# A second pair of norm rows, and the second encoder turn behind eight of twelve products

## The diff under test

The norm rows get a second pair of places, chosen by the parity of the stage, so that the cross stage's pair lies beside that of the self stage, and the MLP's pair takes the self stage's place. Their loads move from slot 0 of groups 14 and 30 to slot 0 of groups 10 and 26. The reduce that looks for the largest values (`look_norm`) becomes a step of its own in slot 2 of groups 11 and 27, and the rest of the scaling runs in slot 2 of groups 12 and 28. Apart from that, while the next group is a cross group, the second output row is cut after eight of its twelve matmuls, no longer after six; the turn of the encoder's second block lies at that cut.

```diff
-        norm_row = sb("norm_row", [P, 2, H])
+        norm_rows = sb("norm_row", [P, 2, 2, H])
...
+        peak_norm = sb("peak_norm", [P, 2])
...
-                sp.dma_start(norm_row[:, i], vec.rearrange("(a n) -> a n", a=1).to_broadcast([P, H])
+                sp.dma_start(norm_rows[:, st % 2, i], vec.rearrange("(a n) -> a n", a=1).to_broadcast([P, H])
                              ).then_inc(norm_in, 16)
...
+            def norm_of(g, i):
+
+                return norm_rows[:, 0 if leads(g) else int(crosses(g)), i]
...
-                        if n == 0 and isinstance(g, int) and g in (NG - 2, gN - 2):
-                            sp.wait_ge(s["xn_done"], (g + 2) * GB)
-                            load_norm(sp, CROSS if g == NG - 2 else UP)
+                        if n == 0 and isinstance(g, int) and g in (NG - 6, gN - 6):
+                            if g == gN - 6:
+                                sp.wait_ge(s["xn_done"], NG * GB)
+                            load_norm(sp, CROSS if g == NG - 6 else UP)
...
-                    def rows(g, unit, half, bank, lhs, done):
+                    def rows(g, unit, half, bank, lhs, done, cut=6):
 
                         steps = [(hx, hw, kc) for hx, hw in PASSES for kc in range(KC)]
-                        n = len(steps) // 2
-                        for k in range(half * n, half * n + n):
+                        for k in (range(cut, len(steps)) if half else range(cut)):
                             hx, hw, kc = steps[k]
                             last = nc.tensor.matmul(bank, lhs(hx, kc), weights(g, hw)[:, unit, kc],
-                                                    start=(k == 0), stop=(k == 2 * n - 1))
+                                                    start=(k == 0), stop=(k == len(steps) - 1))
...
-                        rows(g, WO, half, ps_r, lambda h, kc: cT[:, b, h, kc], "o_done")
+                        rows(g, WO, half, ps_r, lambda h, kc: cT[:, b, h, kc], "o_done",
+                             8 if b == 1 and crosses(g + 1) else 6)
...
+                    def look_norm(st):
+
+                        dve.wait_ge(norm_in, 32 * (st + 1))
+                        step(nc.vector.tensor_reduce(peak_norm[:], norm_rows[:, st % 2], AX_X, ALU.max,
+                                                     apply_absolute_value=True))
+
                     def scale_norm(st):
 
-
-                        dve.wait_ge(norm_in, 32 * (st + 1))
                         k = SX + st
-                        step(nc.vector.tensor_reduce(part[:], norm_row[:], AX_X, ALU.max, apply_absolute_value=True))
-                        step(nc.vector.tensor_tensor(big[:, k:k + 1], part[:, 0:1], part[:, 1:2], ALU.add))
+                        step(nc.vector.tensor_tensor(big[:, k:k + 1], peak_norm[:, 0:1], peak_norm[:, 1:2], ALU.add))
                         step(nc.vector.tensor_scalar(big[:, k:k + 1], big[:, k:k + 1], ROOT, None, ALU.mult))
                         powers(k, k + 1)
-                        nc.vector.tensor_scalar(norm_row[:], norm_row[:], up_by[:, k:k + 1], None, ALU.mult
+                        nc.vector.tensor_scalar(norm_rows[:, st % 2], norm_rows[:, st % 2], up_by[:, k:k + 1], None, ALU.mult
                                                 ).then_inc(norm_scaled, 1)
...
-                        if (g, n) in ((NG - 2, 3), (gN - 2, 3)):
+                        if (g, n) in ((NG - 5, 2), (gN - 5, 2)):
+                            look_norm(CROSS if g < NG else UP)
+                        if (g, n) in ((NG - 4, 2), (gN - 4, 2)):
                             scale_norm(CROSS if g < NG else UP)
```

More of the change, by code:

```diff
@@ L938, in centre @@
                         nc.vector.scalar_tensor_tensor(
-                            out=xn[:, b], in0=x_t[:, b], scalar=mv[:, b, 0:1], in1=norm_row[:, 0],
+                            out=xn[:, b], in0=x_t[:, b], scalar=mv[:, b, 0:1], in1=norm_of(g, 0),
                             op0=ALU.subtract, op1=ALU.mult).then_inc(s["centred"], 1)
@@ L947, in norm @@
                         nc.vector.scalar_tensor_tensor(
-                            out=xn[:, b], in0=xn[:, b], scalar=rstd[:, b], in1=norm_row[:, 1],
+                            out=xn[:, b], in0=xn[:, b], scalar=rstd[:, b], in1=norm_of(g, 1),
                             op0=ALU.mult, op1=ALU.add).then_inc(s["xn_done"], 1)
@@ L1209, in _ @@
                     look_self((WK,), 0)
+                    look_norm(SELF)
                     scale_norm(SELF)
@@ L1236, in norm @@
                         pool.wait_ge(s["spread_out"], at(k - 2 * GB))
-                        nc.gpsimd.tensor_tensor(xn[:, b], xn[:, b], norm_row[:, 1], ALU.add).then_inc(s["xn_done"], 1)
+                        nc.gpsimd.tensor_tensor(xn[:, b], xn[:, b], norm_of(g, 1), ALU.add).then_inc(s["xn_done"], 1)
                     def prepare_mask(g, b):
@@ L1543, in norm @@
                         nc.vector.scalar_tensor_tensor(
-                            out=xn[:, b], in0=x_t[:, b % 2], scalar=mv[:, b, 0:1], in1=norm_row[:, 0],
+                            out=xn[:, b], in0=x_t[:, b % 2], scalar=mv[:, b, 0:1], in1=norm_rows[:, 0, 0],
                             op0=ALU.subtract, op1=ALU.mult).then_inc(m["m_centred"], 1)
@@ L1548, in norm @@
                         nc.vector.scalar_tensor_tensor(
-                            out=xn[:, b], in0=xn[:, b], scalar=rstd[:, b], in1=norm_row[:, 1],
+                            out=xn[:, b], in0=xn[:, b], scalar=rstd[:, b], in1=norm_rows[:, 0, 1],
                             op0=ALU.mult, op1=ALU.add).then_inc(m["m_xn_done"], 1)
```

## What the kernel has to compute

```python
ln_out = layernorm(hidden_states, ln1_s, ln1_b)
q, k, v = jnp.split(ln_out @ w_qkv + b_qkv, 3, axis=-1)
ctx = merge_heads(attention(split_heads(q), split_heads(k), split_heads(v), ltor_mask))
x = hidden_states + ctx @ w_ao + b_ao
ln_out = layernorm(x, ln2_s, ln2_b)
q = ln_out @ w_q + b_q
k, v = jnp.split(encoder_states @ w_kv + b_kv, 2, axis=-1)
ctx = merge_heads(attention(split_heads(q), split_heads(k), split_heads(v), cross_mask))
x = x + ctx @ w_co + b_co
ln_out = layernorm(x, ln3_s, ln3_b)
return x + gelu(ln_out @ w1 + b1) @ w2 + b2
```

## The kernel as it stood

| what | value |
|---|---|
| median of 3 runs | 1749.71 us |
| lowest, highest | 1748.39, 1749.95 us |
| the profiled execution's own time | 1751.48 us |
| its span in the trace | 1749.6 us |
| granted clock of TensorE, share of full speed | 0.993 |
| TensorE busy in matmuls (PE) | 1683.1 us, 96% of the span |
| VectorE (DVE) busy | 1039.4 us, 59% |
| ScalarE (ACT) busy | 1037.2 us, 59% |
| GpSimd (POOL) busy | 658.6 us, 38% |

### Profiler output for the unedited kernel

One profiled execution on the slowest core, in us unless ns is written; L12 is line 12 of the kernel. 1 busy time (PEld: TensorE's weight loads), 2 busy tenths in 40 slices (PEclk: granted clock), 3 DMA queues, 4 the chain that ended last, 5 costly groups with the idle time before them and its releaser, 6 DMA issues. The chain is left out here.

```text
span 1749.6 us, 40378 instructions
## 1 busy us (share of the span) xinstructions
PE 1683.1 (96%) x13342; PEld 1038.2 (59%) x13342; DVE 1039.4 (59%) x3584; ACT 1037.2 (59%) x3138; POOL 658.6 (38%) x812
## 2 busy tenths in 40 slices
PE   3799999999999999999999989999999999999999
PEld 2567677776766767767677664444444444444444
DVE  6778888777776678888877773532323242424221
ACT  2578777778877878888788874432323233333332
POOL 0355656565654555655656551201010101011110
PEclk9899999999999999999999999999999999999999
DMA  5232322222231233233333313210202020202010
GB/s 159 82 117 88 102 87 88 86 77 92 95 103 55 84 119 97 101 102 100 100 103 109 97 50 109 73 66 7 71 1 72 0 72 0 72 0 72 0 48 24
DMA packets 83237, 130.31 MB, mean 74 GB/s; under 512 B 14144, under 2 KB 22336, under 8 KB 83136
## 3 DMA queue, kind: packets, MB, share of 16 engines
q1 hardware_dynamic: 83136, 129.04, 22.8%
HBM read 103.83 MB, written 25.17 MB: 74 GB/s over the span
## 5 line engine op out<-in xcount | busy, mean ns | idle before, releaser
L1252 POOL TENSOR_TENSOR a_p_s<-a_p_s,a_rcp 128x512 f32<-128x512 f32 x256 | 266.8, 1042 | 415.0 <-DVE a_rcp L890 414.7
L759 ACT ACTIVATE a_p_s<-a_t_s,a_mx 128x128 f32<-128x128 f32 x1024 | 398.8, 396 | 9.1 <-DVE a_mx L881 9.1
L1436 PE MATMUL m_ps_y<-w,m_g_r 128*128 128x512 f16 x1536 | 353.2, 379 | 0.8 <-DVE m_g_r L1521 0.8
L1422 PE MATMUL m_ps_h<-mlp_xT,w 128*128 128x512 f16 x1536 | 349.8, 379 | 1.7 <-PEq L407 1.7
L1521 DVE SCALAR_TENSOR_TENSOR m_g_r<-m_g_t,up_by,m_g_r 128x512 f16<-128x512 f32 x128 | 103.2, 807 | 407.4 <-ACT m_g_r L1494 407.1
L881 DVE CUSTOM_DVE_ANT_0 a_t_s<-a_ps_s,a_m_add 128x128 f32<-128x128 f32 x1024 | 237.3, 287 | 47.9 <-DVE a_ps_s L871 47.4
L1422 PEld LDWEIGHTS m_ps_h<-mlp_xT,w 128*128 128x128 f16 x1536 | 150.1, 98 | 181.8 <-issue 2.2
L1436 PEld LDWEIGHTS m_ps_y<-w,m_g_r 128*128 128x128 f16 x1536 | 150.2, 98 | 177.6 <-DVE m_g_r L1521 1.3
L1477 ACT ACTIVATE m_g_t<-m_ps_h,bias_cols,back 128x512 f32<-128x512 f32 x128 | 99.4, 776 | 222.6 <-PE m_ps_h L1422 222.6
L1494 ACT ACTIVATE m_g_r<-m_g_t,up_by 128x512 f16<-128x512 f32 x128 | 92.4, 722 | 188.1 <-PE m_ps_y L1436 186.3
L759 ACT ACTIVATION_READ_ACCUMULATOR a_p_s<-a_t_s,a_mx 128x1 f32 x1024 | 197.9, 193 | 0.0
(11 more groups left out here) (118 smaller groups left out, 2267.6 us busy)
## 6 DMA issues: line engine op xcount, KB each, us to landing
w_stage<-in_w SPq DMA_DIRECT2D x64, 256.0 KB, 3.3
a_x_t<-in_x SPq DMA_DIRECT2D x32, 256.0 KB, 2.6
a_res_t<-in_x SPq DMA_DIRECT2D x32, 256.0 KB, 3.0
x_after_self<-a_y_t SPq DMA_DIRECT2D x32, 256.0 KB, 2.0
w_stage<-in_ctx SPq DMA_DIRECT2D x32, 256.0 KB, 3.1
a_x_t<-x_after_self SPq DMA_DIRECT2D x32, 256.0 KB, 2.6
a_enc_t<-in_ctx SPq DMA_DIRECT2D x32, 256.0 KB, 3.4
a_res_t<-x_after_self SPq DMA_DIRECT2D x32, 256.0 KB, 2.9
```

Of the source, the lines that this page charges most:

```text
L759: last = nc.scalar.activation(p_s[:, n % 2, j], t_s[:, n % 2, j], ACT.Exp, scale=-1.0, bias=mx[:, n % 2, j:j + 1], accum_out=sums[:, n % 2 ...
L1252: nc.gpsimd.tensor_tensor(p_s[:, n % 2], p_s[:, n % 2], rcp[:, n % 2].unsqueeze(2).to_broadcast([P, HQ, P]), ALU.mult).then_inc(s["normal" ...
L1422: last = nc.tensor.matmul(ps_h[j % 2][:], w1[hw][:, j // KC, kc, (j % KC) * P:(j % KC + 1) * P], xT[:, hx, kc], start=(k == 0), stop=(k == ...
L1436: last = nc.tensor.matmul(ps_y[b][:], g_r[:, j % 2, hg, b * P:(b + 1) * P], w2[hw][:, j // KC, j % KC], start=(j == 0 and x == 0), stop=(j ...
```

## Forecast, written ahead of the run

The prediction took TensorE, busy 96% of the span, to bound the attention groups. Norm rows 2.6 us plus later turn 3.4 us made 6.0 us, most of it reaching the end: 1744.0 us, range 1741.0 to 1748.0.

## Timing with the edit

Change in run time: -0.67%.

| | before | after |
|---|---|---|
| median | 1749.16 us (4 runs) | 1737.59 us (4 runs) |
| lowest, highest | 1748.39, 1749.95 | 1736.78, 1739.97 |
| ratio, 95% interval | | 0.9933 (0.9921 to 0.9944) |
| span of the profiled execution | 1749.6 | 1736.4 |
| TensorE busy | 1683.1 | 1677.1 |

What follows compares the result with a forecast made beforehand.

Steps and rivals of the forecast that it cites:

- The norm rows: Groups 14 and 30: moving VectorE's reduce and scaling earlier removes the 3.2 us wait for the output row, leaving 2.6 us.
- The later turn: Second encoder turn, 15 groups: two more products ahead of it remove a 0.27 us wait; at most 4.4 us, taken as 3.4.
- the softmax chain: Second encoder turn: the chain through the softmax may take some back, so 3.4 us was taken of at most 4.4.
- two more products: Ahead of the second encoder turn: they take 0.49 us, so the wait goes and the turn starts 0.23 us later.
- The loss from the moved work: Slot 2 of groups 12 and 28: 0.3 us given back at each of two scalings on VectorE.
- the two waits that the forecast took: TensorE, 475 to 1040 us: 4.7 us in 16 times for encoder columns, 3.2 us in two times for the output row.

## Looking back

### Why the prediction was right in direction and too small in size

The forecast was 1744.0 us with a range of 1741.0 to 1748.0; the kernel takes 1737.59 us. Its two sources of gain are the right ones: TensorE no longer waits ahead of the second encoder turn in the cross groups, nor for the output row in groups 14 and 30. Both terms were too small.

**The later turn was taken at 3.4 us and is worth 5.8 us.** Half of the measured 11.6 us is this turn; with the output row of groups 14 and 30, which gives 3.5 us by starts, it is the main cause of the outcome. The forecast took the idle time that the trace shows before the turn, 0.27 us in a usual group and 4.4 us in 15 groups, and took 1.0 us off for the softmax chain. The time that comes back is 0.43 us in each of the eleven groups 16 to 26, 0.21 us in groups 27 to 29, and 0.44 us in group 30: 4.7 + 0.6 + 0.4 us. With the later turn alone the kernel took 1744.32 us, 5.4 us less than the 1749.74 us of before; the gain of group 30 is missing there, as its queries still wait for the output row.

The step that failed is the reading of idle time. A product of 512 columns has a length of 0.379 us in the trace, but in an unbroken stream the next one starts 0.216 us after it. The trace counts idle time only from the end of the last product, so it leaves out 0.379 - 0.216 = 0.16 us that the stream would have filled. Six products take 6 x 0.216 = 1.30 us of the stream; the turn started 1.72 us after the first of them, and the difference is the 0.43 us, to 0.01 us. The same slip priced two more products at 0.49 us and moved the turn 0.23 us later; they take 0.43 us of the stream, and the turn starts 1.73 us after the first of eight. With the cut at seven products the trace shows 0.05 us idle and a middle group is still 0.22 us longer than with eight, so the loss goes by starts.

The Trainium skill, "TensorE: Matmul & The Clock Gate", section "Step-by-step: what each phase is for", says that the drain of one matmul overlaps the next one's fill, and gives some 216 ns from start to start at 512 columns; under "Single matmul latency" it gives (398 + N) / 2.4 ns, which is 379 ns. The starts in the trace agree with the first, at 216 ns. The trace has 379 ns as well, but the ends of matmuls in it are modelled, so that is no measurement of the latency.

**The 1.0 us taken off for the softmax chain became 0.7 us of another wait.** In the middle groups nothing was given back: the second low half starts at 746.16 us and takes 0.75, and the keys that need it start at 747.36 without a wait. In groups 27 to 29 some 0.22 us each is given back, 0.7 us in all of the 15 x 0.43 us: there ScalarE splits a weight of the MLP ahead of its half of the turn, and the keys wait up to 0.17 us for VectorE's low half behind it.

**The norm rows were taken at 2.6 us and are worth some 4.7 us.** With them alone the kernel took 1744.73 us, 5.0 us less than before. By starts TensorE gets back 2.16 us in group 14 and 1.37 us in group 30, where the idle times were 1.99 and 1.22 us; the same 0.16 us is missing in each. The loss from the moved work was put at 0.6 us and is 0.07, 0.10 and 0.09 us in groups 11, 12 and 27, and nothing in group 28. Two gains were not foreseen, though the same view of TensorE's waits in the kernel before (475 to 1040 us) names them, behind the two waits that the forecast took:

```profile
PE a_ps_c L585 <- DVE a_xT L905: 0.6, 1, 0.6
...
PE a_ps_c L648 <- DVE a_xT L905: 0.3, 1, 0.3
```

The second of these is a turn in group 14. The loads of the norm rows went into the DMA queue ahead of a weight piece, and ScalarE stood idle 0.58 us for that piece; with the loads four groups ahead that wait is gone and the turn is 0.43 us earlier. A kernel with this alone, and the reduce and the scaling still in groups 14 and 30, shows the earlier turn, with no effect on the total that can be timed (1749.90 us). The first is in group 30: a weight split of VectorE took 1.84 us beside an add of GpSimd and held up a column flip, for which TensorE waited; 0.9 us by starts. The split takes 0.84 us after the change. Early loads alone leave it at 1.83 us, and moving the reduce to group 27 as well brings it to 0.84 us.

**What is no gain of the change.** The two profiled executions differ by 13.2 us. Of that 1.25 us lie ahead of the first group's output, and 1.7 us are products at the lower clock behind the idle time in group 14 (granted clock 0.63 of full speed from 500 to 504 us), which two other executions with the same idle time of 1.99 us did not have: that of the later turn alone and that of the early loads alone. The rest, 10.3 us, is within the timed interval of 0.9921 to 0.9944 (9.8 to 13.8 us), and near the 10.4 us that the later turn and the norm rows gained when each ran alone.

**What stays open.** That the reduce in group 27 changes the order of VectorE and GpSimd three groups later is seen in the runs with it and without it; by which path it does is not shown. Nor is it known what made the clock fall behind 1.99 us of idle time in one execution and not in the others.

### What to carry to other kernels

Price a wait of TensorE from start to start: take the time from one start to the next in an unbroken stream for the instructions ahead of it, and not the idle time that begins at the modelled end of the last one. Short idle times understate the loss the most; 0.27 us here stood for 0.43 us in a usual group, and 0.05 us for 0.22 us. Take every wait that the view names: two of 0.6 and 0.3 us that the forecast left out came back as 0.9 and 0.43 us. Work that an in-order engine does ahead of something on the path belongs into that engine's idle slots, even several groups ahead, where moving a reduce of 1.2 us and a scaling of 1.75 us on VectorE cost at most 0.1 us each.

### What the runs showed of the hardware

The same idle time of 1.99 us on TensorE was followed by the lower of the clock's two levels (1.2 GHz) in one execution (12 products in 2.26 us) and by full clock in two others (1.48 and 1.49 us). One trace is not enough to price what the clock costs behind a wait.

VectorE's weight split takes 0.84 us where it starts 0.37 us ahead of GpSimd's add of a norm row, and that add then 1.59 us for its usual 1.27; where the records of both start within 0.02 us, the split takes 1.83 us and the add 1.27. The Trainium skill, "SBUF — State Buffer", section "SBUF: two separate sides", says that a VectorE instruction with two inputs in SBUF and a GpSimd instruction that reads SBUF share a pair of ports as an exclusive lock, so that whichever starts first keeps it for the whole instruction and the other blocks. The lengths in these traces agree in part: one or the other grows, by 1.0 or 0.3 us. That the first one keeps the ports is not shown: the split that grew starts 0.02 us ahead of the add, and the split of 0.84 us started 0.30 us before the end of GpSimd's multiplication (985.10 + 1.04 = 986.14 us) and took only 0.09 us more than the split of 0.75 us in group 14.
